# Group norm and windowed attention: four heads scored by products of 128 rows and four key slots

### What does this kernel compute?

```
x: (4, 32, 98, 384); 32 groups, 12 heads of 32 channels
n = group_norm(x)                      # over 32 x 98 positions x 12 channels, no affine
q, k, v = split(n @ w_qkv.T)           # per position (98) and head: 32 tokens x 32 channels
a = softmax(causal(q @ k.T / sqrt(32)))  # 32 x 32 for each position and head
out = x + (a @ v) @ w_proj.T + b_proj
```

### What was edited?

Of the three chunks, the first two keep their paired products. The third chunk's keys are written four times into a new `k_quad`, once for each head, the other heads' channels at zero. One product of 128 rows and 128 columns (four key slots) then scores all four heads of a position, on four positions of the array (the column quarters). They are issued behind the paired products of the tile. The scores lie in three groups of 128 columns in `so_bank`, of which `o_bank` is now the second half; the heads of `probs` lie in that order, and `place` finds them again. The mask is four slots wide. `sums` and `moments` of the norm now lie in `k_quad1`, and 16 small memsets fill `place_in_quad`.

```diff
+PAIRED = KC - 1
-        k_pair = [sb(f"k_pair{i}", [P, KC, BLOCK_MAX // T, PAIR, T]) for i in range(2)]
+        k_pair = [sb(f"k_pair{i}", [P, PAIRED, max(BLOCK_N[i::2]) // T, PAIR, T]) for i in range(2)]
+        k_quad = [sb(f"k_quad{i}", [P, max(BLOCK_N[i::2]) // T, QUADS, T]) for i in range(2)]
...
-        mask = sb("mask", [P, PAIR, T])
+        mask = sb("mask", [P, QUADS, T])
+        place_in_quad = sb("place_in_quad", [P, QUADS])
...
-        s_bank = ctx.enter_context(nc.psum_tensor("s_bank", [P, PAIR, 512], F32))
-        o_bank = ctx.enter_context(nc.psum_tensor("o_bank", [P, PAIR, 512], F32))
+        so_bank = ctx.enter_context(nc.psum_tensor("so_bank", [P, 2 * PAIR, 512], F32))
+        o_bank = so_bank[:, PAIR:2 * PAIR, :]
...
+        def tile_scores(t):
+            first = (1, 3)[t % 2] * HALF
+            flat = so_bank[:, :, :].rearrange("p b m -> p (b m)")[:, first:first + KC * 5 * HALF]
+            return flat.rearrange("p (g m) -> p g m", g=KC)[:, :, 0:P]
+        def scores_of(t, run):
+            return tile_scores(t)[:, run, :]
+        def place(c, h):
+            return HC + h if c == KC - 1 else h // PAIR * 2 * HC + c * PAIR + h % PAIR
...
-                for c in range(KC):
+                for c in range(PAIRED):
                     for q in range(n // T):
                         for r in range(PAIR):
                             at = slice(HALF * r, HALF * r + HALF)
-                            to = t % 2 * KC * HALF + c * HALF
-                            mm = pe.matmul(s_bank[T * q:T * q + T, r, to:to + HALF],
+                            mm = pe.matmul(scores_of(t, 2 * r)[T * q:T * q + T, HALF * c:HALF * c + HALF],
                                            qT[b % 2][at, c, first + T * q:first + T * q + T],
                                            k_pair[b % 2][at, c, first // T + q, :, :].rearrange("p s k -> p (s k)"),
                                            start=True, stop=True, tile_position=(HALF * r, T * q))
+                    if c == PAIRED - 1:
+                        for q in range(n // T):
+                            mm = pe.matmul(scores_of(t, 1)[T * q:T * q + T],
+                                           qT[b % 2][:, KC - 1, first + T * q:first + T * q + T],
+                                           k_quad[b % 2][:, first // T + q, :, :].rearrange("p s k -> p (s k)"),
+                                           start=True, stop=True, tile_position=(0, T * q))
                 mm.then_inc(scored, 1)
...
-                for slot in range(PAIR):
-                    a = act.activation(k_pair[i % 2][:, e, 0:BLOCK_N[i] // T, slot, :], src.rearrange("p (n k) -> p n k", k=T),
-                                       ACT.Identity, bias=k_bias[:, e, slot:slot + 1], scale=parity[:, slot:slot + 1])
+                if e < PAIRED:
+                    dst, chosen, biases = k_pair[i % 2][:, e], parity, k_bias[:, e]
+                else:
+                    dst, chosen, biases = k_quad[i % 2], place_in_quad, quad_bias
+                for slot in range(PAIR if e < PAIRED else QUADS):
+                    a = act.activation(dst[:, 0:BLOCK_N[i] // T, slot, :], src.rearrange("p (n k) -> p n k", k=T),
+                                       ACT.Identity, bias=biases[:, slot:slot + 1], scale=chosen[:, slot:slot + 1])
...
-                dve.tensor_tensor(p.rearrange("p (c r s) k -> p c r (s k)", c=KC, r=PAIR), scores, masks, ALU.add).then_inc(masked, 1)
+                dve.tensor_tensor(p.rearrange("p (g h) k -> p g (h k)", g=KC), tile_scores(t)[0:n], masks, ALU.add).then_inc(masked, 1)
```

More of the change, by code:

```diff
@@ L63 @@
 SCRAP = max(PIECE_W[i] for i in SUMMED)
+SUMMED_BY_VECTOR = max(PIECE_W[i] for i in SUMMED if i not in SCALAR_SUMMED)
 SUMS_WIDE = P
@@ L185, in windowed_norm_attention_kernel @@
         below_ref = sb("below_ref", [P, 1])
-        moments = sb("moments", [P, 1 + SUMS_WIDE])
-        sums = sb("sums", [P, len(SUMMED), SUMS_WIDE])
+        sums = k_quad[1][:, 0:len(SUMMED), :, :].rearrange("p n s k -> p n (s k)")
         scalar_total = sb("scalar_total", [P, 3])
@@ L191, in windowed_norm_attention_kernel @@
         mean = sb("mean", [P, 1])
+        moments = k_quad[1][:, len(SUMMED):len(SUMMED) + 2, :, :].rearrange("p n s k -> p (n s k)")[:, 0:1 + SUMS_WIDE]
         rstd = sb("rstd", [P, 1])
         bias = sb("bias", [P, KC])
-        k_bias = sb("k_bias", [P, KC, PAIR])
+        k_bias = sb("k_bias", [P, PAIRED, PAIR])
+        quad_bias = sb("quad_bias", [P, QUADS])
         b_in = sb("b_in", [P, KC])
@@ L207, in windowed_norm_attention_kernel @@
         group_wide = o_bank[:, 1, 1:1 + SUMS_WIDE]
-        scraps = [k_pair[i][:, :, :, :, :].rearrange("p e n s k -> p (e n s k)")[:, 0:2 * SCRAP] for i in range(2)]
+        scraps = [k_pair[i][:, :, :, :, :].rearrange("p e n s k -> p (e n s k)") for i in range(2)]
         def v_of(t):
@@ L422, in attend @@
                                            v_of(t)[at, head * HD:(head + 1) * HD],
-                                           pT_pair[t % 2][at, head, :, :].rearrange("p s t -> p (s t)")[:, 0:wide],
+                                           pT_pair[t % 2][at, place(c, h), :, :].rearrange("p s t -> p (s t)")[:, 0:wide],
                                            start=True, stop=True, tile_position=(HALF * r, HD * h))
@@ L567, in mask_and_peak @@
                 p = probs[t % 2][0:n]
-                at = t % 2 * KC * HALF
-                scores = s_bank[0:n, :, at:at + KC * HALF].rearrange("p r (c m) -> p c r m", c=KC)
-                masks = mask[0:n, :, :].rearrange("p s k -> p (s k)").unsqueeze(1).unsqueeze(1).to_broadcast([n, KC, PAIR, HALF])
-                dve.tensor_tensor(p.rearrange("p (c r s) k -> p c r (s k)", c=KC, r=PAIR), scores, masks, ALU.add).then_inc(masked, 1)
+                masks = mask[0:n, :, :].rearrange("p s k -> p (s k)").unsqueeze(1).to_broadcast([n, KC, P])
+                dve.tensor_tensor(p.rearrange("p (g h) k -> p g (h k)", g=KC), tile_scores(t)[0:n], masks, ALU.add).then_inc(masked, 1)
                 dve.wait_ge(masked, t + 1)
@@ L615, in keep_bias @@
                     dve.tensor_scalar(bias[:, e:e + 1], column, -1.0, None, ALU.mult).then_inc(bias_kept, 1)
+                elif e < PAIRED:
+                    dve.tensor_scalar(k_bias[:, e, :], parity[:, :], column, -1.0, ALU.mult, ALU.mult).then_inc(k_bias_kept, 1)
                 else:
-                    dve.tensor_scalar(k_bias[:, e, :], parity[:, :], column, -1.0, ALU.mult, ALU.mult).then_inc(k_bias_kept, 1)
+                    dve.tensor_scalar(quad_bias[:, :], place_in_quad[:, :], column, -1.0, ALU.mult, ALU.mult).then_inc(k_bias_kept, 1)
             def split_w_lo(steps):
@@ L657, in sum_distance @@
                 i, done = SUMMED[n], n - len(SCALAR_SUMMED)
-                at = SCRAP * (done % 2)
+                at = SUMMED_BY_VECTOR * (done % 2)
                 wait(dve, vector_summed, done - 1)
@@ L677, in _ @@
                     dve.memset(parity[T * q:T * q + T, slot:slot + 1], float(q % PAIR == slot)).then_inc(parity_ready, 1)
+                for slot in range(QUADS):
+                    dve.memset(place_in_quad[T * q:T * q + T, slot:slot + 1], float(q == slot)).then_inc(parity_ready, 1)
             for i in RANGED:
@@ L697, in _ @@
             split_w_lo(range(4))
-            dve.wait_ge(parity_ready, QUADS * PAIR)
+            dve.wait_ge(parity_ready, QUADS * (PAIR + QUADS))
             keep_bias(PROLOGUE[0])
@@ L779, in _ @@
                 pool.affine_select(out=mask[at, :, :], in_=mask[at, :, :], compare_op=ALU.is_ge, fill=MASKED,
-                                   base=0, pattern=[[0, PAIR], [-1, T]], channel_multiplier=1).then_inc(mask_ready, 1)
+                                   base=0, pattern=[[0, QUADS], [-1, T]], channel_multiplier=1).then_inc(mask_ready, 1)
             pool.wait_ge(mask_ready, QUADS)
```

### Where does the old version spend its time?

One profiled execution on the slowest core, in us unless ns is written; L12 is line 12 of the kernel. 1 busy time (PEld: TensorE's weight loads), 2 busy tenths in 40 slices (PEclk: granted clock), 3 DMA queues, 4 the chain that ended last, 5 costly groups with the idle time before them and its releaser, 6 DMA issues.

```text
span 121.9 us, 3943 instructions; the slowest of 8 cores (120.0 to 121.9 us)
## 1 busy us (share of the span) xinstructions
PE 105.8 (87%) x1670; PEld 95.3 (78%) x1670; DVE 75.4 (62%) x164; ACT 58.3 (48%) x109; POOL 62.0 (51%) x70
## 2 busy tenths in 40 slices
PE   0010599999999999999999999999999999999990
PEld 0010346889999999888898889999999999887890
DVE  1057749579119840399155946983995699787542
ACT  4036799399750973346773523871641440230200
POOL 7849981220002990089449962890695289162000
PEclk9999999999999999999999999999999999999999
DMA  2999999950002000000000000000000000500464
GB/s 64 215 268 308 322 311 330 328 211 3 5 3 48 6 0 0 5 0 0 5 5 3 0 5 5 0 5 0 5 0 5 5 0 0 202 0 5 194 250 153
DMA packets 3617, 9.98 MB, mean 82 GB/s; under 512 B 560, under 2 KB 1552, under 8 KB 3600
## 3 DMA queue, kind: packets, MB, share of 16 engines
q1 hardware_dynamic: 3600, 9.74, 25.1%
HBM read 7.18 MB, written 2.41 MB: 79 GB/s over the span
## 4 chain that ended last, share of the span: by engine, by line
PE 85%; DMA 8%; DVE 2%; SPq 1%; POOL 0%; issue 0%; ACT 0%; DVEq 0%; ACTq 0%
PE acc L388 32%; PE acc L383 17%; PE acc L385 16%; DMA x_all<-in_x 8%; PE s_bank L402 6%; PE o_bank L421 6%; PE acc L430 5%; PE o_bank L340 3%; DVE raw L633 2%; PE acc L370 1%; SPq L307 1%; POOL rstd L791 0%; ACT w_hi L540 0%; DVE x_all L606 0%; DVE var L693 0%
## 5 line engine op out<-in xcount | busy, mean ns | idle before, releaser
L739 POOL TENSOR_TENSOR probs<-probs,peak 128x384 f32<-128x384 f32 (+1 forms) x13 | 10.8, 832 | 34.4 <-DVE peak L573 34.4
L746 POOL TENSOR_TENSOR p_pair<-probs,inv_pair 128x768 f32<-128x768 f32 (+1 forms) x13 | 19.3, 1484 | 2.2 <-DVE inv_pair L582 0.9
L571 DVE TENSOR_TENSOR probs<-s_bank,mask 128x384 f32<-128x384 f32 (+1 forms) x13 | 7.2, 550 | 18.0 <-PE s_bank L402 18.0
L388 PE MATMUL acc<-x_hi,w_hi 128*128 128x386 f32 (+3 forms) x72 | 17.1, 344 | 0.3 <-ACT w_hi L540 0.3
L388 PE MATMUL acc<-x_lo,w_hi 128*128 128x386 f32 (+3 forms) x72 | 16.9, 344 | 0.0
L388 PE MATMUL acc<-x_hi,w_lo 128*128 128x386 f32 (+3 forms) x72 | 16.8, 341 | 0.0
L496 ACT ACTIVATE k_pair<-acc,k_bias,parity 128x384 f32<-128x384 f32 (+2 forms) x24 | 14.6, 673 | 2.6 <-PE acc L388 2.3
L388 PEld LDWEIGHTS acc<-x_hi,w_hi 128*128 128x128 f32 x72 | 12.7, 189 | 1.2 <-issue 0.5
L388 PEld LDWEIGHTS acc<-x_hi,w_lo 128*128 128x128 f32 x72 | 12.6, 189 | 0.8
L388 PEld LDWEIGHTS acc<-x_lo,w_hi 128*128 128x128 f32 x72 | 12.6, 189 | 0.8
L755 POOL TENSOR_TENSOR x_all<-x_all,v_bias 128x384 f32<-128x384 f32 (+1 forms) x13 | 13.2, 1017 | 0.0
(11 more groups left out here) (89 smaller groups left out, 198.9 us busy)
## 6 DMA issues: line engine op xcount, KB each, us to landing
w_raw<-in_w SPq DMA_DIRECT2D x4, 576.0 KB, 14.5
x_all<-in_x SPq DMA_DIRECT2D x2, 576.0 KB, 7.0
out<-x_all SPq DMA_DIRECT2D x2, 576.0 KB, 3.0
x_all<-in_x SPq DMA_DIRECT2D x2, 512.0 KB, 12.2
x_all<-in_x SPq DMA_DIRECT2D x1, 768.0 KB, 9.8
x_all<-in_x SPq DMA_DIRECT2D x3, 256.0 KB, 12.7
out<-x_all SPq DMA_DIRECT2D x1, 768.0 KB, 3.4
x_all<-in_x SPq DMA_DIRECT2D x1, 432.0 KB, 10.8
```

The costliest lines, as they stand in the source:

```text
L388: mm = pe.matmul(dst, ws[wi][:, KINDS.index(kind), k, e * P:(e + 1) * P], xs[xi][:, k, last - n:last], **flags)
L739: pool.tensor_tensor(p, p, peak[0:n, t % 2, :].unsqueeze(2).to_broadcast([n, H, T]), ALU.subtract).then_inc(shifted, 1)
L746: pool.tensor_tensor(p_pair[t % 2][0:n], probs[t % 2][0:n].unsqueeze(2).to_broadcast([n, H, PAIR, T]), inv_pair[0:n, t % 2].unsqueeze(3).t ...
```

### How fast was the old version?

| | before |
|---|---|
| median of 3 runs | 123.05 us (122.92 to 123.09) |
| the profiled execution's own time | 123.61 us |
| its span (slowest core) | 121.9 us |
| PE busy | 105.8 us (87%) |
| PEld busy | 95.3 us (78%) |
| DVE busy | 75.4 us (62%) |
| POOL busy | 62.0 us (51%) |
| ACT busy | 58.3 us (48%) |
| granted TensorE clock, by core | 0.997 to 1.0 |

### What did the forecast say?

TensorE was taken to bound the kernel, scoring costs moving the end one for one. Streaming and half the shape-change gaps, 0.15 us a tile over twelve full tiles plus a little, made 1.6 us: 124.6 us, range 122.2 to 126.4.

### Did it help?

Change in run time: +4.7%.

| | before | after |
|---|---|---|
| median | 122.98 us (122.75 to 123.09, 4 runs) | 129.08 us (127.89 to 129.84, 4 runs) |
| ratio | | 1.0466 (95% interval 1.0373 to 1.0559): slower |
| the profiled execution's own time | 123.61 us | 129.65 us |
| its spans, by core | 120.0 to 121.9 us | 124.7 to 127.9 us |
| PE busy, slowest core | 105.8 us | 110.1 us |

The execution of 129.84 us counts as slow: the ratio goes by the other three, whose mean is 128.68 us, and the median by all four. In three of the four executions one core's granted clock falls for a while (0.983 to 0.987 over the span), and that core is then the slowest; in the one execution in which all eight stood at 1.0 the time was 127.89 us.

A forecast was written before the change was run, and what follows sets the result against it.

The forecast's parts named there:

- The wide products are bound by streaming: In each tile's scores: 8 wide records, two per position at an estimated 120 ns, take 0.24 us, adding 0.07 us a tile.
- Full tiles are bound by issue, a record every 10.8 ns: Scores before: a position gets a record every 86 ns but could take one every 60 ns; removing 16 saves 0.17 us.
- Two changes of the array's shape a tile, of which half was charged: Around each tile's wide products: two gaps of some 0.09 us, up to 0.17 us; by halving, 0.15 us a tile was taken.
- a little: Last tile's scores: an unspecified small loss added to twelve full tiles at 0.15 us, within 1.6 us in all.
- for overlap: Sum over all tiles' scores: the total loss was rounded down to 1.6 us because of overlap.
- ScalarE's extra evictions are absorbed: Third chunk's key writes: 2 x 0.58 us more per block, absorbed by prologue waits of 0.89 and 1.01 us.
- The mask addition: VectorE's mask addition to the scores: claimed to keep its size.
- The strongest way to the other side: Scores: wide products overlap paired neighbours, only issue counts; 0.086 us saved a tile, 1.1 us in all, 121.9 us.

### Why was the prediction wrong: right in direction, too small in the scores, and without the code?

Forecast: 124.6 us, 122.2 to 126.4, a loss of 1.6 us. Measured: 129.08 us.

**The main cause, in two parts.** About half of the 6.1 us is the scores themselves. With the six idle products of the prologue cut into 48 small ones, which puts 168 more instructions ahead of the scores, the changed kernel takes 126.17 us, 3.05 us over the kernel before, which took 123.12 us beside it. The other half, 129.08 - 126.17 = 2.9 us of the median (2.5 us by the mean of 128.68 us that the ratio goes by), is not the work of the wide products but the position of the code. At the scores of the third and fourth pair of tiles TensorE waits for instructions, 0.95 to 1.80 us and 0.44 to 0.72 us in every core; with the 168 instructions both waits are gone. In three executions of four the clock of a core falls besides, and that core ends last. In the one execution with all clocks at 1.0 the time was 127.89 us, so the waits are worth about 1.7 us (127.89 - 126.17; one execution) and the clock the remaining 1.2 us of the median.

**The wide products are bound by streaming (right).** The forecast took about 0.24 us for two wide records in a row at each position of the array (a record is one of the two that an f32 product leaves in the trace). The wide stretch takes 0.36 us where the 16 records it replaces took 0.17. With wide products of half as many columns it took 0.24 us and the stretch from the first projection to the last products 1.4 us less, which is 13 tiles x 0.11 us: streaming is what the wide products pay.

**Full tiles are bound by issue, a record every 10.8 ns (right only on average).** In the kernel before, the first 32 records of every burst of 96 start within 0.24 us, 7.7 ns apart, which is one every 61 ns at each of the eight positions, as fast as in the last tile. The other 64 take 0.74 to 0.81 us, 11.6 to 12.6 ns each. In the changed kernel a tile has just 32 paired records in a row, and all of them go at the faster pace. What holds the later ones back was not tested.

**Two changes of the array's shape a tile, of which half was charged (the first step that failed).** The terms were 0.07 us of streaming and up to 0.17 us of gaps; half of the gaps gave 0.15 us a tile, and 12 x 0.15 = 1.8 us, with "a little" for the last tile, was set down as 1.6 us "for overlap". The wide products do not overlap the paired ones. Measured are 0.21 us a full tile and 0.42 us for the last one (0.68 against 0.26 us), 2.9 us in all. At each change into the wide shape 0.146 us pass from the start of the last paired record to that of the first wide one: about 0.06 us of streaming and, as an estimate, the 0.09 us that the forecast halved. On the way out it is 0.20 us, about 0.12 of it streaming. Unhalved, its terms give 12 x 0.24 = 2.9 us; that this meets the total is in part luck, as the full tiles cost less and the last one more. With both tiles' wide products issued together, twelve changes fewer, the stretch fell by 0.75 us, or 0.06 us a change. A gap is not gained whole, because the longer run of paired products is slower: its first 32 records start within 0.24 us, its second 32 take 0.40 us. The Trainium skill, "TensorEngine Tiling (Array Packing)", section "Key Properties", says that changing the tiling mode drains TensorE. The trace agrees, with a gap at every change.

**The position of the code (the step that was missing).** The forecast counted the fewer instructions only as issue time. They also moved every later instruction by 32 a group (two tiles) against the 256-instruction blocks in which code comes. A pair's scores and second products (probabilities times values) are some 355 instructions in 2.6 us. Where a block begins 53 or 109 instructions into such a burst, the next block's packet starts only inside the burst, takes 0.9 to 1.4 us, and is of use about 1.4 us after landing; TensorE has come to the end of its block by then. In the kernel before, the packet at the third pair of tiles started at 58.6 to 59.0 us on one core, ahead of the scores at 60.91 us. That this is position and not the change is shown by the 168 instructions put into the prologue: they bring the changed kernel from 129.08 to 126.17 us and the kernel before, which has no wide product, from 123.12 to 134.07 us, with four gaps of 1.76 to 2.39 us on its slowest core. The Trainium skill, "Runtime: NRT & Kernel Launch", section "Instruction fetch mechanics", says that code is refilled in 16 KiB blocks of 256 instructions while the current block runs, and that crossing a boundary is mostly hidden. The block size agrees with the packets (12 in 0.20 MB) and the two gaps (512 instructions apart); in these bursts the fetch is not hidden, and the measurement decides.

**The clock (nothing was forecast for it).** Where a kernel has these waits, a core's granted clock falls to the 1.2 GHz level within 1.2 us behind the end of some of them: 19 times in the profiled executions of three such kernels, and not once at that place in five kernels without them.

**ScalarE's extra evictions are absorbed (right).** ScalarE's busy time rose from 58.3 to 62.8 us, and TensorE's waits from 24 us on name it once, for 0.3 us at the first weights, as before the change. The mask addition stayed at 550 ns.

**The strongest way to the other side** (wide products overlapping the paired ones, 121.9 us) did not come about: the paired products of the next tile start 0.36 us after the wide ones, with nothing between.

What stays open: the trace shows when a packet lands and when TensorE goes on, not what fills the 1.4 us between, nor what starts a packet. And waits of nearly the same length were followed by a fall of the clock on some cores and not on others.

### What carries over to other kernels?

A product that does more per instruction pays where issue is the limit only if its streaming also fits: here 16 records at 0.17 us became 8 at 0.36 us. Add the gaps at changes of shape in full unless a row shows them overlapping: halved they gave 1.6 us, and 2.9 us were measured. And where hundreds of small products stand in a burst, ask at which instruction the code blocks begin before trusting a difference of a few per cent: a kernel that was fast may have been fast by its position, so look for "issue" gaps at the same instruction in all cores, and shift the code to tell them apart.

### What was not expected of the hardware?

- A wait for code was 0.44 to 2.39 us long, and ended 1.24 to 1.57 us after the packet had landed, in all 80 gaps of three profiled executions (the changed kernel, and the kernel before with its code shifted in two ways).
- Small products (64 rows, 64 columns, eight positions) start 7.7 ns apart for the first 32 records of a burst and some 12 ns apart behind them.
- Behind an idle stretch of 1.65 us the granted clock of a core stood at 0.50 (the 1.2 GHz level) from 66 to 68 us although TensorE was busy again, and cost 1.6 us. The other cores, with waits of 0.95 to 1.80 us, kept 1.0 at that place.
- Products that only fill idle time can go with a loss of the same kind: with 42 of them at about 8 us VectorE's statistics ended later, TensorE of core 3 stood idle for 1.4 us waiting for them, and its clock then stood at 0.61 and 0.54 from 22 to 26 us. That the small products caused this is not shown.
